# Gathers of routed experts issued six experts ahead, in front of the scatter

### What does this kernel compute?

```python
x = x + 0.5 * _ffn(_layernorm(x))
x = x + _attn(_layernorm(x))
x = x + 0.5 * _ffn(_layernorm(x))

def _ffn(h):
    ...
    xb = jnp.zeros((E, CAP + 1, Hd), x.dtype).at[eid, pos].set(h_rep)
    g = jnp.einsum('ech,eih->eci', xb, w_gate)
    u = jnp.einsum('ech,eih->eci', xb, w_up)
    inter = jax.nn.silu(g) * u
    yb = jnp.einsum('eci,ehi->ech', inter, w_down)
    y = yb[eid, pos] * w_slot[:, None]
    routed = y.reshape(-1, K, Hd).sum(axis=1)
    ...
    return routed + shared
```

### Which lines change?

GpSimd's loop has one more condition. Up to expert 6 the gather of e + 5 stays where it was. From expert 6 on the loop waits for the output of expert e + 1, issues the gather of e + 6 into the buffer that this output has set free, and only then scatters expert e. At e = 6 both gathers are issued, and at e = 26 to 31 none is; the number of gathers, scatters and buffers is the same.

```diff
 GATHERED = 5
+FURTHER_FROM = 6
...
             for e in range(E):
                 pool.wait_ge(y_ready, 2 * e + 2)
-                if e + GATHERED < E:
+                if e + GATHERED < E and e <= FURTHER_FROM:
                     gather(e + GATHERED)
+                if e + GATHERED + 1 < E and e >= FURTHER_FROM:
+                    pool.wait_ge(y_ready, 2 * e + 4)
+                    gather(e + GATHERED + 1)
                 scatter(e)
```

### What did one profiled run look like?

One profiled execution on the slowest core, in us unless ns is written; L12 is line 12 of the kernel. 1 busy time (PEld: TensorE's weight loads), 2 busy tenths in 40 slices (PEclk: granted clock), 3 DMA queues, 4 the chain that ended last, 5 costly groups with the idle time before them and its releaser, 6 DMA issues.

```text
span 1610.5 us, 23857 instructions
## 1 busy us (share of the span) xinstructions
PE 1467.1 (91%) x8434; PEld 1228.5 (76%) x8436; DVE 1108.0 (69%) x2095; ACT 1026.0 (64%) x2041; POOL 761.6 (47%) x649
## 2 busy tenths in 40 slices
PE   5999989989993889999999999988999889999994
PEld 4877778879882778887887888766787768888883
DVE  5659868877673456766666677665658968868772
ACT  6861558877773466666667666665763438878873
POOL 0114246566643466556556655511113235566564
PEclk9999999999996799999999999999999999999998
DMA  8736479999995101111111121022864559999984
GB/s 281 247 121 206 119 262 288 290 263 270 257 257 85 58 27 40 40 54 53 39 40 53 43 90 53 34 73 69 285 201 142 152 163 314 291 262 296 288 233 59
DMA packets 112773, 257.60 MB, mean 160 GB/s; under 512 B 21168, under 2 KB 22128, under 8 KB 112400
## 3 DMA queue, kind: packets, MB, share of 16 engines
q1 hardware_dynamic: 90128, 204.16, 38.8%
q0 software_dynamic: 22528, 51.92, 15.6%
HBM read 187.27 MB, written 68.76 MB: 159 GB/s over the span
## 4 chain that ended last, share of the span: by engine, by line
PE 38%; DMA 12%; DVE 5%; POOL 5%; ACT 3%; issue 3%; DVEq 2%; SPq 0%; ACTq 0%; POOLq 0%
DMA out<-e_y,slots 11%; PE a_bank L91 5%; PE a_bank L93 4%; PE a_bank L92 4%; POOL out L947 4%; PE a_bank L1640 3%; PE a_wide L1631 2%; PE a_wide L1628 2%; PE a_wide L1632 2%; PE a_bank_o L91 2%; PE a_bank_o L93 2%; PE a_bank_o L92 2%; DVEq L1453 1%; PE a_bank L1607 1%; PE d_ps_down L91 1%
## 5 line engine op out<-in xcount | busy, mean ns | idle before, releaser
L1035 DVE TENSOR_TENSOR e_w_lo<-e_raw,e_w_hi 128x1024 fp32r<-128x1024 f32 x192 | 233.9, 1219 | 30.1 <-ACT e_w_hi L973 30.0
L1564 POOL TENSOR_SCALAR t_prob<-t_prob,t_inv 128x128 f32<-128x128 f32 (+7 forms) x128 | 111.5, 871 | 227.5 <-DVE t_inv L1460 227.4
L973 ACT ACTIVATE e_w_hi<-e_raw 128x1024 fp32r<-128x1024 f32 x192 | 202.1, 1053 | 0.0
L940 POOL DMA_INDIRECT e_xg<-htab,slots x128 | 151.9, 1186 | 71.6 <-issue 35.7
L1105 PE MATMUL e_ps_gate<-e_xt,e_w_hi 128*128 128x384 f32 x512 | 164.0, 383 | 0.0
L1105 PE MATMUL e_ps_up<-e_xt,e_w_hi 128*128 128x384 f32 x512 | 151.0, 360 | 0.0
L947 POOL DMA_INDIRECT x_after_ffn<-e_y,slots x64 | 103.4, 1616 | 94.2 <-DMA x_after_ffn<-e_y,slots 83.9
L427 POOL TENSOR_SCALAR d_inter<-d_inter 128x512 f32<-128x512 f32 x32 | 26.2, 818 | 254.5 <-DVE d_inter L560 254.3
L947 POOL DMA_INDIRECT out<-e_y,slots x64 | 101.5, 1585 | 85.9 <-DMA out<-e_y,slots 75.3
L1339 ACT ACTIVATE t_prob<-a_wide,t_neg_max,a_q_scale 128x128 f32<-128x128 f32 (+7 forms) x128 | 106.4, 832 | 55.2 <-DVE t_neg_max L1454 55.0
L1106 PE MATMUL e_ps_gate<-e_xt,e_w_lo 128*128 128x192 f32 x512 | 132.2, 258 | 0.0
(11 more groups left out here) (223 smaller groups left out, 4438.2 us busy)
## 6 DMA issues: line engine op xcount, KB each, us to landing
e_raw<-in_w_experts SPq DMA_DIRECT2D x192, 512.0 KB, 6.2
htab<-d_h SPq DMA_DIRECT2D x16, 1024.0 KB, 5.2
d_x<-in_x SPq DMA_DIRECT2D x16, 512.0 KB, 6.8
d_xs<-in_x SPq DMA_DIRECT2D x32, 256.0 KB, 3.5
x_after_ffn<-d_xs SPq DMA_DIRECT2D x32, 256.0 KB, 3.2
q_x<-x_after_ffn SPq DMA_DIRECT2D x32, 256.0 KB, 3.1
t_res<-x_after_ffn SPq DMA_DIRECT2D x32, 256.0 KB, 2.7
x_after_attention<-t_res SPq DMA_DIRECT2D x32, 256.0 KB, 2.0
```

The source lines that it names most:

```text
L940: pool.indirect_dma_start(xg[e % GATHERED][q][:, :], None, htab, row).then_inc(gathered[e % GATHERED], 16)
L973: act.activation(third(w_hi[e % 2], c), third(raw[e % 3], c), ACT.Copy).then_inc(hi_ready, 1)
L1035: dve.tensor_tensor(third(w_lo[e % 2], c), third(raw[e % 3], c), third(w_hi[e % 2], c).bitcast(F32), ALU.subtract).then_inc(lo_ready, 1)
L1564: pool.tensor_scalar(prob[:, u, 0:width(i)], prob[:, u, 0:width(i)], inv[:, u:u + 1], 1.0, ALU.mult, ALU.mult).then_inc(p_ready, 1)
```

### How fast was the old version?

| | before |
|---|---|
| median of 3 runs | 1615.91 us (1600.69 to 1620.8) |
| profiled execution | 1612.33 us, span 1610.5 us |
| mean granted clock of TensorE | 0.969 of full speed |
| busy, share of the span | TensorE 91%, VectorE 69%, ScalarE 64%, GpSimd 47% |
| gathers (L940), issue on GpSimd | 128 of 1186 ns, 151.9 us |
| scatters (L947), issue on GpSimd | 64 of 1616 ns and 64 of 1585 ns, 204.9 us |
| GpSimd idle until a scatter has landed | 83.9 us in the first layer, 75.3 us in the second |

### Faster or slower?

The kernel after takes 1595.8 us, the median of 12 runs (1592.65 to 1603.6), against 1610.08 us (1596.44 to 1620.8) for 12 runs of the kernel before. The ratio compares fast runs alone; the quotient of the two medians is 0.991. The profiled executions differ by more, 1593.16 us and a span of 1591.4 us against 1612.33 us and 1610.5 us.

A forecast was written before the change was run, and what follows sets the result against it. The prediction took the chain of scatters, each waiting for the one before to land, to set the end. About 2 us saved against 1 to 4 us of new wait in each layer summed to within 5 us of zero: 1614 us, range 1601 to 1625.

The forecast's parts named there:

- The chain of scatters sets the end: Second routed-expert stage: the chain that ended last is almost only scatters, 52.9% their DMA and 16.9% their issue on GpSimd.
- The change takes no gather, no scatter and no landing from the chain: Routed-expert stages: scatters stay 8.53 us apart; with fewer stalls TensorE only runs ahead of them and the end stays.
- The size of a stall: TensorE's waits for gathers: 22.3 us, each stall recorded for weight load and matmul, so about 11 us.
- Without a gather behind them the last scatters save about 2 us in each layer: Gathers end one expert earlier; a scatter with none following lands 4.32 us after its second half, not 6.48.
- The new wait costs 1 to 4 us in each layer, once, as a scatter pushed back stays back: GpSimd before a scatter: 0.6 us behind for expert 18, up to 4 us where GpSimd lags less.
- the strongest way to the other side: Each TensorE stall now holds the scatters too, twice in each layer at 4 us: 1632 us.

### Why was the prediction wrong?

The main cause: with the gathers ahead of the scatters, TensorE never waits for gathered rows in the running stage. A kernel that got only this, by a sixth buffer of gathered rows and without the new wait, took 1596.8 us and a ratio of 0.9945, as the change did (1595.8 us, 0.9938). A kernel that got only the new wait was slower, 1627.3 us and 1.0135; nearly all of that is 0.5 us more from each landing to the next scatter, as its two waits stand directly in front of the scatter.

Not all of the 18 us between the forecast of 1614 us and the measured 1595.8 us is the change: the 1615.91 us that the forecast started from was the median of three runs, and the median of twelve is 1610.08 us.

Point by point:

- *The chain of scatters sets the end.* Right: it did before and does after. In the window of experts 6 to 25 of the second layer GpSimd and the scatter's DMA are nearly the whole chain.
- *The change takes no gather, no scatter and no landing from the chain, and so the end stays; TensorE's stalls for gathers shrink, but TensorE then only runs ahead.* This is the step that failed. It took the gap between two scatters, 8.53 us read from one place, for a property of the scatters. It depends on what else is on the DMA engines: with three quarters of the weight loads left out, the same scatters and gathers in the same order came 8.0 us apart, at TensorE's pace, and GpSimd waited for outputs. With full loads they came 9.0 and 8.6 us apart before (first and second layer) and 8.4 us after. So taking away TensorE's stalls did move the end, by 0.55% with the sixth buffer alone.
- *The size of a stall.* It was read from the waits alone, about 11 us for the second layer. About 3 us of it is the wait for the rows of expert 1 at the start of the stage, which the change leaves. And the wait is only the first part of a stall. One stall of the kernel before, in the timeline of TensorE:

```profile
1424.49 0.40 PE L93 MATMUL e_ps_down<-e_w_hi,e_in_lo 128*96 128x512 f32 x1
1427.77 1.54 PE L1094 MATMUL e_ps_t<-ident,e_xg 96*128 96x96 f32 x8 [2.89 <-DMA e_xg<-htab,slots]
1429.02 0.67 PE L1105 MATMUL e_ps_gate<-e_xt,e_w_hi 128*128 128x384 f32 x1
1429.49 0.36 PE L1106 MATMUL e_ps_gate<-e_xt,e_w_lo 128*128 128x192 f32 x1
1429.65 0.57 PE L1105 MATMUL e_ps_gate<-e_xt,e_w_hi 128*128 128x384 f32 x1
```

and the windows around it, also of the kernel before (length, busy times, granted clock, DMA share, GB/s):

```profile
1420.00:1428.00 8.00, 5.11 (x30) 3.95 (x29) 6.04 (x9) 5.18 (x9) 6.57 (x5) 0.97 0.93 263
1428.00:1436.00 8.00, 8.00 (x39) 8.00 (x39) 4.03 (x6) 3.77 (x6) 4.73 (x4) 0.61 1.03 274
1436.00:1444.00 8.00, 8.00 (x54) 7.14 (x54) 4.87 (x8) 6.11 (x10) 6.48 (x6) 1.00 0.95 192
```

TensorE stands idle for 2.89 us; after that the granted clock of the next 8 us is 0.61, mostly the lower of its two levels, 1.2 GHz, and a matmul with 384 columns (L1105) shows 0.57 us where it shows 0.36 us at 2.4 GHz. The expert's output came 14.1 us after the one before, not 8.0. The Trainium skill (*TensorE: Matmul & The Clock Gate*, section *Part 1: The HAM clock gate*) puts it as "the default state is throttled, and activity releases the throttle". The trace agrees with 0.61 behind this stall and 1.00 in the stage of the kernel after, which has none.

Then the rest follows. A weight buffer is loaded again only when its expert has been split, and that moves with TensorE. Behind the stall the DMA engines fall to 192 GB/s for 8 us, where the kernel after moves 292 and 291 GB/s over the stage. The scatters cannot use the gap: each waits for the one before, and even at the end of a layer, with no gather beside them, their starts are about 6.8 us apart. Later the loads have to be made up on engines that are full, and the scatters share them; this step is argued, and no run shows it by itself. When TensorE was delayed on purpose by about 4.5 us at two experts of each layer, in the kernel with six buffers, the rate in the stage fell from 292 and 287 to 282 and 276 GB/s and the time rose by 10.6 us; in the second layer, where no scatter waited for an output, the layer still took 7.7 us longer, with 6.58 us to the landing of a scatter's second half instead of 6.26. That is the link which the prediction denied.

In the change itself the landings show this link clearly in the first layer only. The second half of a scatter landed there in 6.83 us on average before and 6.25 us after, nearly all of the 11.5 us that experts 6 to 25 gained. In the second layer it was 6.38 and 6.29 us, about 2 of the 4.3 us; most of the rest is GpSimd issuing the two halves 1.82 us apart instead of 1.96. Each of these is one trace. In the kernel before no scatter from expert 1 on was held up by its own output, as GpSimd was 6 us or more behind.

The Trainium skill (*DMA: Bandwidth & Descriptors*, section *Issuing engines are not separate DMA queues*) says that transfers run on the same 16 DMA engines and interleave, whichever engine started them. The traces agree: a scatter half landed in a median of 6.3 us beside full weight loads and in 4.9 us beside a quarter of them.

- *Without a gather behind them the last scatters save about 2 us in each layer.* Right: from the scatter of expert 25 to that of 31 it is 44.1 us instead of 45.9 in the first layer and 41.8 instead of 44.2 in the second, 1.9 and 2.5 us.
- *The new wait costs 1 to 4 us in each layer, once, as a scatter pushed back stays back.* It held for where it acts: the gap from expert 5 to 6, which also takes in a second pair of gathers, grew from 9.4 to 11.1 and from 8.6 to 10.9 us. Later GpSimd is 14 to 16 us behind the outputs, more than the wait asks for. As the strongest way to the other side the prediction had each stall of TensorE hold the scatters too, at 1632 us. It did not come about: with the change there is no stall left to hand on. With the wait alone, where the stalls remain, 1627.3 us lies near that figure by chance, as only two of 40 scatters waited for the later output last, 0.8 us in all.

What stays open is how much of a stall's price is the wait and how much the lower clock; no run kept one without the other.

### What carries over to other kernels?

When a queue of small transfers sets the end and the DMA engines read as full, look at what the other traffic on them depends on. An engine off that chain still matters if its progress releases the large loads: here a stall of it left the DMA engines partly empty for a while, and that time was not made up. If possible buy the earlier prefetch with one more buffer rather than by holding back the consumer's output: it gave the same time here, and with light traffic the held-back scatter alone cost 12.5 us. And look at where an added wait stands: with two waits directly in front of the scatter each restart took 0.5 us more.

### What was not expected of the hardware?

A wait of 2.89 us on TensorE ended in an output that came 6.1 us late (14.1 instead of 8.0 us), with the clock granted at 0.61 over the 8 us behind it. And leaving out three quarters of the weight loads took the landing of a scatter half from 6.3 to 4.9 us and that of a gather from 6.6 to 4.1 us, though they are issued from another engine's queue. A scatter behind two waits in a row started 0.74 to 0.80 us after the landing that it waited for, and 0.27 us after it where gathers stood between the waits; the runs do not show why.
